# Softmax stage of a graph network: score sums and subtractions of the maxima on GpSimd

### Which function is being tuned?

```python
row, col = (edge_index[0], edge_index[1])
alpha = leaky_relu(s_src[row] + s_dst[col], negative_slope=0.2)
m = maximum(segment_max(alpha, row, num_segments=N), 0.0)
ex = exp(alpha - m[row])
seg_sum = segment_sum(ex, row, num_segments=N)
deg = segment_sum(ones((E,)), row, num_segments=N)
denom = seg_sum + (E - deg)[:, None] * exp(-m)
alpha_n = ex / denom[row]
```

### What does the change do?

GpSimd, behind its scatters, makes the score sums of the quarters 1 to 3 (12 instructions of 416 slots) once VectorE has added the first carries (`s_carry0`), and VectorE waits for each quarter (`s_sum`). After VectorE's `later` has spread a head's maximum (`s_later`), GpSimd subtracts it (4 instructions of 1664 slots) and releases ScalarE's exponential (`s_mr`). VectorE keeps quarter 0. Four semaphores that are only counted up and never waited on become one (`s_go`), which every engine counts up.

```diff
@@ -742,6 +742,7 @@
                 s_endr, s_endt, s_carr, s_cart = sem("ends_ready"), sem("ends_turned"), sem("carry_ready"), sem("carry_turned")
                 s_mr, s_exp = sem("max_taken"), sem("exp_ready")
                 s_dn, s_ln, s_r0 = sem("denominator_ready"), sem("log_ready"), sem("first_reciprocal_ready")
+                s_carry0, s_sum, s_later = sem("first_carry_added"), sem("scores_added"), sem("maxima_spread")
                 s_lr, s_ls, s_ld = sem("lowrow_ready"), sem("lowrow_stored"), sem("dst_digits_ready")
                 block = ctx.enter_context(nc.Block())
                 recs = rec_d.rearrange("(p c) f -> p c f", p=P)
@@ -761,6 +762,16 @@
                     for a in range(NB):
                         pool.indirect_dma_start(head_d, bass.IndirectOffsetOnAxis(ap=head_i[:, a:a + 1], axis=0),
                                                 head[:, a, :], None).then_inc(s_heads, 16)
+                    pool.wait_ge(s_carry0, 1)
+                    for k in range(1, CH):
+                        pool.wait_ge(s_in[k], 16)
+                        at = slice(k * SC, (k + 1) * SC)
+                        for h in range(HEADS):
+                            ins = pool.tensor_tensor(al[:, h, at], al[:, h, at], fld[:, at, h], ALU.add)
+                        ins.then_inc(s_sum, 1)
+                    for h in range(HEADS):
+                        pool.wait_ge(s_later, h + 1)
+                        pool.tensor_tensor(al[:, h, :], al[:, h, :], sc[:, h, :], ALU.subtract).then_inc(s_mr, 1)
 
                 @block.tensor
                 def _(pe):
@@ -882,12 +893,16 @@
                     rows = [al[:, h, :] for h in range(HEADS)]
                     carried(0, rows, ALU.add, False)
 
+                    v.engine_nop().then_inc(s_carry0, 1)
                     for k in range(CH):
-                        v.wait_ge(s_in[k], 16)
                         at = slice(k * SC, (k + 1) * SC)
-                        for h in range(HEADS):
-                            ins = v.tensor_tensor(al[:, h, at], al[:, h, at], fld[:, at, h], ALU.add)
-                        link(ins)
+                        if k == 0:
+                            v.wait_ge(s_in[0], 16)
+                            for h in range(HEADS):
+                                ins = v.tensor_tensor(al[:, h, at], al[:, h, at], fld[:, at, h], ALU.add)
+                            link(ins)
+                        else:
+                            v.wait_ge(s_sum, k)
                         link(v.scalar_tensor_tensor(out=al[:, :, at], in0=al[:, :, at], scalar=SLOPE, in1=al[:, :, at],
                                                     op0=ALU.mult, op1=ALU.max))
                         for h in range(HEADS):
@@ -909,8 +924,7 @@
                     link(v.tensor_scalar(low_out[:, :], low_in[:, :], BLK - 1, None, ALU.bitwise_and))
                     carried(1, [sc[:, h, :] for h in range(HEADS)], ALU.max, True)
                     for h in range(HEADS):
-                        link(later(h, sc[:, h, :], ALU.max))
-                        v.tensor_tensor(al[:, h, :], al[:, h, :], sc[:, h, :], ALU.subtract).then_inc(s_mr, 1)
+                        later(h, sc[:, h, :], ALU.max).then_inc(s_later, 1)
                     v.tensor_copy(lowrow[:, :], low_out[:, :]).then_inc(s_lr, 1)
 
                     for h in range(HEADS):
...
                 def gather(g, par):
                     pool.wait_ge(s_ix[par], (g - par) * 8 + 16)
-                    pool.sem_inc(s_go2, 1)
+                    pool.sem_inc(s_go, 1)
```

More of the change, by code:

```diff
@@ L147, in build @@
         last = sb("last", [P, 1], F32)
-        s_go = sem("pool_begun")
+        s_go = sem("work_begun")
         heads_kept = top.enter_context(ExitStack())
@@ L506, in build @@
                 s_lk, s_red, s_rec = sem("looked_up"), sem("lookup_reduced"), sem("record_ready")
-                s_m2, s_lb = sem("minus_two_ready"), sem("load_begun")
+                s_m2 = sem("minus_two_ready")
                 s_b, s_deg, s_sum = sem("base_chain"), sem("degree_ready"), sem("sums_ready")
@@ L995, in build @@
             s_const, s_dist, s_neg = sem("g_constants"), sem("g_distances_ready"), sem("g_minus_ready")
-            s_go2, s_tb, s_lb = sem("gather_begun"), sem("g_turn_begun"), sem("g_load_begun")
             block = ctx.enter_context(nc.Block())
@@ L1013, in load @@
                             sp.wait_ge(s_q[par][u], (g - par) * 16)
-                        sp.sem_inc(s_lb, 1)
+                        sp.sem_inc(s_go, 1)
                         sp.wait_ge(s_oh, (g - 1) * 2)
@@ L1338, in turn @@
                         pe.wait_ge(s_eaT, g * 2 - 2)
-                    pe.sem_inc(s_tb, 1)
+                    pe.sem_inc(s_go, 1)
                     for u in range(PG):
```

### What does the profiler show before the change?

How to read it: one execution, slowest core, us unless ns; L and a number is a source line. 1 busy time by engine, 2 the same in 40 slices (tenths; PEclk the granted TensorE clock), 3 DMA queues, 4 the chain that set the end, 5 groups by cost and what they waited for, 6 DMA issues and landing times. The chain is left out here.

```text
span 5445.0 us, 98814 instructions
## 1 busy us (share of the span) xinstructions
PE 4072.6 (75%) x22602; PEld 3401.9 (62%) x22799; DVE 3598.5 (66%) x8070; ACT 3045.4 (56%) x4591; POOL 3265.0 (60%) x3491
## 2 busy tenths in 40 slices
PE   5777777777777777700699987777777777777778
PEld 5666666666666666500699965666666666666666
DVE  8854444444444444429999986777777777777776
ACT  5455554555555455401677756666666666666665
POOL 2357777777777777750000005777777777777774
PEclk9988888888888888855899999999999999999999
DMA  8875555555555554495200036666666666666665
GB/s 311 307 213 144 139 139 138 142 140 138 141 142 139 137 142 139 146 91 16 58 0 0 0 94 170 147 145 146 146 144 146 144 146 145 145 146 144 147 143 137
DMA packets 1212394, 735.04 MB, mean 135 GB/s; under 512 B 929706, under 2 KB 1031268, under 8 KB 1205580
## 3 DMA queue, kind: packets, MB, share of 16 engines
q1 hardware_dynamic: 862700, 336.19, 31.0%
q0 software_dynamic: 131616, 276.04, 17.5%
q10 hardware_dynamic: 218048, 122.49, 7.6%
HBM read 562.85 MB, written 165.09 MB: 134 GB/s over the span
## 5 line engine op out<-in xcount | busy, mean ns | idle before, releaser
L1057 POOL DMA_INDIRECT g_q<-q_d,g_aux x1664 | 1580.4, 950 | 1408.2 <-DMA pw<-g_q 901.1
L575 POOL DMA_INDIRECT rec_d<-rec,place x1568 | 1538.5, 981 | 499.5 <-issue 475.3
L1359 PE MATMUL g_hp<-pw,g_mix 128*128 x3328 | 875.8, 386 | 308.8 <-ACT g_mix L1256 302.4
L688 PE MATMUL lk<-tab_sd,low 128*128 128x196 f32 x3136 | 1058.5, 425 | 0.0
L1370 PE MATMUL g_ap<-g_hid,g_oh 128*128 128x256 f32 x3328 | 879.8, 387 | 145.1 <-DVE agg L1162 138.6
L624 DVE TENSOR_REDUCE rank<-equal 128x4 f32<-128x512 bf16 x392 | 261.5, 684 | 1024.1 <-ACT equal L552 1008.5
L1276 ACT ACTIVATE g_hid<-g_q 128x512 f32<-128x512 f32 x832 | 524.0, 630 | 719.2 <-DVE g_q L1148 706.2
L1359 PEld LDWEIGHTS g_hp<-pw,g_mix 128*128 128x128 f32 x3328 | 615.9, 190 | 466.5 <-issue 391.1
L1148 DVE TENSOR_TENSOR g_q<-g_hp,g_q 128x512 f32<-128x512 f32 x832 | 573.9, 690 | 484.1 <-DMA g_q<-q_d,g_aux 352.6
L685 PE MATMUL lk<-mask,hx 122*128 122x245 bf16 x1568 | 482.8, 308 | 436.0 <-ACT low L541 436.0
L552 ACT ACTIVATE equal<-rk,minus_two 128x512 bf16<-128x512 f32 x392 | 260.4, 685 | 967.4 <-DMA rec_d<-rec,place 645.6
(11 more groups left out here) (231 smaller groups left out, 4997.2 us busy)
## 6 DMA issues: line engine op xcount, KB each, us to landing
low_row<-rows_d SPq DMA_DIRECT2D x392, 256.0 KB
rec_d<-pad ACTq DMA_DIRECT2D x49, 1152.0 KB, 4.3
g_ea<-rec_d SPq DMA_DIRECT2D x208, 256.0 KB, 4.5
rec<-in_ea ACTq DMA_DIRECT2D x196, 256.0 KB
hx_row<-rows_d SPq DMA_DIRECT2D x392, 98.0 KB
g_lrow<-low_row_d SPq DMA_DIRECT2D x208, 128.0 KB
g_q<-q_d,g_aux POOLq DMA_INDIRECT x1664, 2.9
rec_d<-rec,place POOLq DMA_INDIRECT x1568
```

Source lines behind the costliest of these rows:

```text
L575: pool.indirect_dma_start(rec_d, bass.IndirectOffsetOnAxis(ap=place[0:n, at, j:j + 1], axis=0), rec[0:n, at, j, :], None).then_inc(s_sc[at ...
L688: mm = pe.matmul(to[:, NB:LK], low[:, par, 1, slots], tab_sd[:, :, :].rearrange("p h a -> p (h a)"), start=False, stop=True, skip_group_ch ...
L1057: pool.indirect_dma_start(qg[:, par, j, :], None, q_d, bass.IndirectOffsetOnAxis(ap=aux[:, par, j, F_IDX - F_LOW:REC - F_LOW].bitcast(I32) ...
L1359: mm = pe.matmul(hp[u][:, k * HID:(k + 1) * HID], mix[:, par, 2 * u + k, :], pw[:, bass.ds(b[k], 1), :].rearrange("p o f -> p (o f)"), sta ...
```

### How fast was the old version?

| | before |
|---|---|
| median of 3 runs | 5449.72 us (5447.16 to 5450.56) |
| the profiled execution | 5446.73 us, span 5445.0 us |
| VectorE busy in the whole span | 3598.5 us (66%) |
| GpSimd busy in the whole span | 3265.0 us (60%) |
| 2450 to 2550 us (softmax stage): VectorE, ScalarE, GpSimd busy | 98.67, 18.45, 0.00 us |
| 2550 to 2650 us: VectorE, ScalarE, GpSimd busy | 96.60, 31.17, 0.00 us |

### What did the forecast say?

VectorE was taken to bound the softmax stage; with turns, 27 us of GpSimd work come in for 18.3 us out, less about 2 us of overlap, a loss of 7 us: 5456 us predicted, range 5433 to 5467.

### What happened to the run time?

The kernel needs nearly the same time, 0.14% more.

The kernel takes 5457.52 us (median of 40 runs, 5448.9 to 5461.46) against 5449.63 us before (40 runs): 7.9 us longer, ratio 1.0014 with a 95% interval of 1.0009 to 1.0019. The profiled execution has a span of 5451.9 us, 6.9 us more than that of the kernel before.

A forecast was written before the change was run, and what follows sets the result against it.

The forecast's parts named there:

- VectorE sets the pace of this stage: Softmax stage: VectorE busy 98.67 us of 100, GpSimd idle; VectorE's gains or losses reach the kernel's end one for one.
- The two engines take turns where both read two tiles of SBUF: Softmax stage, likelier case: 27 us come in for 18.3 out, less about 2 us of overlap, a loss of 7 us.
- No row of the trace before shows such turns: Trace before the change: no row shows VectorE and GpSimd taking turns; the claim rests on the Trainium skill.
- GpSimd's prices: Moved softmax work: 1.1 us per 416-column sum, 3.5 us per 1664-column subtraction; 13 + 14 = 27 us of GpSimd work.
- 2 us of overlapping start-up: Moved softmax work: about 2 us of GpSimd's start-up overlaps VectorE's work and comes off the 27 us.
- 18.3 us removed from VectorE: Softmax stage: twelve 893 ns sums and four 1892 ns subtractions leave VectorE, 10.7 + 7.6 = 18.3 us.
- The rival of a 17 us gain from independent engines: Softmax stage: GpSimd mostly keeps ahead, gain some 17 us, 5433 us; chance of faster by over 0.2% is 0.25.
- The merged semaphore costs nothing: Merged start semaphore: it has no waiter and should cost nothing.

### Why was the prediction right?

The forecast was a small loss, 5456 us, against a measured 5457.5 (5449.6 before). The result lies within 0.2% of the time before, a case to which the prediction gave a chance of 0.42.

**The main cause: VectorE and GpSimd take turns, so work moved from one to the other is added, not overlapped, and GpSimd is the slower of the two at it.** To take turns means here that a VectorE step which comes up while a GpSimd instruction runs is held until that one is nearly done, and the next GpSimd instruction is held by the VectorE step in its turn. The sixteen moved instructions freed 17.6 us of VectorE's time (three quarters of the sums at 3.34 us, counted from start to start, and four subtractions at 1.9 us) and stretched the VectorE steps beside them by 25.9 us. In the trace after the change the stretched steps are four sums 6.57 instead of 3.32 us, one leaky step 2.85 instead of 1.89, two sets of four scans 7.80 and 7.81 instead of 3.77 and 4.01 (12.0 us together); then the four steps that spread the carried maxima 14.41 instead of 7.54 us, a cast 4.52 instead of 1.02 and the first product with an exponential 5.38 instead of 1.87 (13.9 us together). 25.9 - 17.6 = 8.3 us; the stage grew by 8.2 us and the kernel by 7.9 us.

Point by point:

- *VectorE sets the pace of this stage, so gains and losses there pass through one for one.* Right: the stage's 8.2 us came out as 7.9 us at the end.
- *The two engines take turns where both read two tiles of SBUF.* The prediction argued this and held that no row of the trace before showed it. It was right, and three measurements show it. With VectorE doing all of its own work and GpSimd doing the same sixteen instructions on other tiles, used by nobody, the kernel took 27.2 us longer (5468.5 against 5441.4 us). Eight two-input VectorE subtractions took 28.84 us beside four of GpSimd's, and 15.37 us beside four fills, which read nothing. And eight reductions, which read one tile, took 15.33 us beside GpSimd's subtractions, undelayed. The GpSimd subtractions beside them were the same ones that stretched VectorE's subtractions, and the reductions even read one of their tiles. The Trainium skill, "SBUF — State Buffer", section "Who interferes with whom", says that a VectorE instruction with two SBUF inputs contends with a GpSimd instruction that reads SBUF, but not with one that only writes: the runs agree on both counts (28.84 and 15.37 us). It counts for scans and for steps whose two inputs are the same tile, too: the leaky step reads `al` twice and was stretched by 0.96 us.

- *No row of the trace before shows such turns.* Wrong, and worth knowing, for the sign was there to be read. In a stage near the start of that trace GpSimd adds 49 columns 196 times while VectorE compares two inputs (start us, us, engine, line, operation):

```profile
150.79 0.28 POOL L287 TENSOR_TENSOR tot<-tot,src_i 128x49 f32<-128x49 f32 x1 [0.86 <-ACT src_i L448]
150.85 0.64 DVE L368 TENSOR_TENSOR flat_i<-high_src,iota_b 128x392 bf16<-128x392 bf16 x1
152.01 0.56 DVE L368 TENSOR_TENSOR flat_i<-high_src,iota_b 128x392 bf16<-128x392 bf16 x1
152.75 0.56 POOL L287 TENSOR_TENSOR tot<-tot,src_i 128x49 f32<-128x49 f32 x1 [1.68 <-ACT src_i L448]
```

  The comparison of L368 took 0.55 to 0.56 us in each of the 37 cases in which none of these additions ran beside it, and over 0.6 us in 137 of the 159 in which one did. The addition took 0.28 us in each of the 14 cases without a two-input VectorE step beside it, and up to 1.15 us otherwise. The 472 ns from which the prediction bounded GpSimd's price is the mean of all of these, so it already held waiting.

- *GpSimd's prices, taken as 1.1 us for a sum of 416 columns and 3.5 us for a subtraction of 1664, 27 us in all, less 2 us of overlapping start-up.* Nearly right: VectorE was held for 1.0 us by each sum and for 3.5 us by each subtraction, 25.9 us in all against the 25 expected. Undisturbed, GpSimd's subtraction takes 3.70 us, of which VectorE loses 3.4 to 3.5; no run shows one of its sums undisturbed (1.70 us is the shortest). The closeness is in part luck. Both prices were picked between bounds (0.8 to 1.4 us and 1.8 to 4.5 us), which by the same sum give anything from 4 us faster to 15 us slower. The bounds rest on a fill of 2304 columns in 2008 ns, which is 0.87 ns a column and not the stated 0.83, and they hold a fixed part of about 0.4 us an instruction that the prediction doesn't name. That 2 us of GpSimd's start-up overlap was a guess too; for the subtractions the durations give 4 x 0.2 us. The Trainium skill, "GPSIMD Engine Reference", section "Performance versus the Vector engine", gives 4497 ns for an addition of 2048 float32 columns, which makes an estimate of 2.2 ns a column. The 3696 ns for 1664 columns here, 2.2 ns a column, agree.

- *18.3 us removed from VectorE.* 0.7 us too much. It was added up from mean durations of 893 ns, but on VectorE each sum's duration overlaps the next one's: four sums took 3.32 us on the timeline, not 3.57. Elapsed time in the timeline, not the sum of mean durations, is what an engine gets back.

- *Within the parts:* with the sums alone moved to GpSimd the trace showed +2.2 us (measured +1.8, not clear of zero), and with the subtractions alone +6.2 us (measured +7.2). A sum removes 0.84 us and costs 1.0; a subtraction removes 1.9 and costs 3.5. The subtractions are three quarters of the loss.

- *The rival of a 17 us gain from independent engines* is excluded by each of these. *The merged semaphore costs nothing*: likely, but shown only to within a few microseconds. The stage's own 8.2 us leave nothing of the 7.9 us for it, and behind the stage the trace after the change is 1.4 us shorter than the one before. It wasn't run by itself.

The windows view of the kernel after the change shows how such a loss looks (window, its length, then busy us and count of TensorE, weight loads, VectorE, ScalarE, GpSimd):

```profile
2466.90:2506.00 39.10, 0.00 (x0) 0.00 (x0) 38.75 (x25) 3.08 (x3) 23.84 (x12) 0.50 1.16 26
2532.30:2556.50 24.20, 0.00 (x0) 0.00 (x0) 24.15 (x6) 10.95 (x8) 20.37 (x4) 0.50 0.04 18
```

VectorE is busy for 62.9 of these 63.3 us. That doesn't say that it works at its own pace: 25.9 of them are time in which it was held up by GpSimd, and the profile books them in the instructions' durations, with no idle time and no releaser.

ScalarE's exponentials, which now wait for GpSimd's subtractions, cost nothing by coming later: the first began at 2539.7 us instead of 2534.2, and VectorE, still held up, came for it at 2551.1 us.

### What carries over to other kernels?

Before elementwise work goes from VectorE to an idle GpSimd, look at what VectorE does meanwhile. If its steps read two SBUF tiles, or are copies and casts like those here, two-input work on GpSimd takes turns with them: the change gains VectorE's time for the work and loses GpSimd's (here 1.9 us won, 3.5 us lost for 1664 columns). Of VectorE's steps that were tried beside it, only the one-input reduction ran undelayed (eight in 15.33 us). So moved work could pay beside such steps, or where VectorE would be idle; no run here moved work to such a place. The sign of the fault in a trace is not idle time but the same instruction with two durations, short alone and longer by a constant for each instruction of the other engine. Look for it in the trace that you have, in any stage in which both engines work, before you make the change.

### What did the runs show of the hardware that was not expected?

- The turns are strict while both have work: in the trace after the change GpSimd's twelve sums and VectorE's steps alternate one for one. A short VectorE step and a long one are each delayed by one GpSimd sum (0.90 to 1.97 us, and 1.89 to 2.85), in no case there by two. In return a GpSimd sum takes 1.93 us beside VectorE's sums of 0.90 us and 2.91 us beside a leaky step of 1.89 us:

```profile
2467.04 1.93 POOL L770 TENSOR_TENSOR pw<-pw,agg 128x416 f32<-128x416 f32 x1 [60.24 <-DVEq L896]
2474.60 2.91 POOL L770 TENSOR_TENSOR pw<-pw,agg 128x416 f32<-128x416 f32 x1
```

- A copy, with one input, is held up as well: 1.02 us undisturbed for 1664 columns, 4.39 us beside a GpSimd subtraction and 2.27 us beside a fill. Here a fill, which hinders no subtraction, does hinder a copy. These are single copies from the kernel with the added pairs of instructions, beside a fill, beside a subtraction and alone:

```profile
2677.95 2.27 DVE L956 COPY hd<-pw 128x1664 f32<-128x1664 f32 x1
2706.81 4.39 DVE L956 COPY hd<-pw 128x1664 f32<-128x1664 f32 x1
2724.51 1.03 DVE L956 COPY hd<-pw 128x1664 f32<-128x1664 f32 x1
```

  Per column the copy takes 0.61 ns where the reduction takes 1.13 ns. The Trainium skill, "SBUF — State Buffer", section "Who interferes with whom", says that copies and casts can enter a mode that uses the pair of ports shared with GpSimd; the durations agree with it.
- GpSimd suffers alike: its fill of 1664 columns takes 1.48 us beside VectorE's subtractions and 2.36 us beside its copies.
